# Distances and trace-back of an alignment in one block, by pieces and halves, and products of zeros on TensorE during the norms of five stages

## The diff under test

The 18 products of zeros in the first stage go. A tile `nothing` of zeros is set once, at the start, and TensorE multiplies it with itself into an unused bank: 2 products of 512 columns after each output projection of the attentions, 8 ahead of the transposes of the cross-attention, 7 in the router, 8 during the first norm of the mamba stage and 16 of 256 columns at the start of its passes, 8 in the alignment and 12 in the feed-forward.

In the alignment the distances are transposed, multiplied, rooted and refined piece by piece with another order of instructions, and GpSimd makes the refinement of the last two pieces. The trace-back moves into the block of the distances as a class, and the separate wait for all stored costs goes. It takes the costs in two bands (lanes 0 to 5, then 6 and 7), makes `enter` on VectorE, does the scans and lookups in halves of 256 columns with a carried column between them, and splits the scan of `start`. The copy of the core's own rows moves behind the last product's inputs.

```diff
-WARM = 18
...
-                pe.wait_ge(nothing_set, 1)
-                for _ in range(WARM):
-                    pe.matmul(bank[:, 7, :], nothing[:, 0:P], nothing[:], start=True, stop=True)
...
+FILL = 8
+def fill(pe, chip, n=FILL):
+    nothing = chip.early.nothing
+    for _ in range(n):
+        pe.matmul(chip.bank[:, 7, :], nothing[:, 0:P], nothing[:], start=True, stop=True)
...
             if early:
                 early.tensor(pe)
+            fill(pe, chip, 2)
...
             def _(pe):
+                fill(pe, chip)
                 feature_major(pe, chip, xn, t_done, ln.ready)
...
+        fill(pe, self.chip, FILL - 1)
         feature_major(pe, self.chip, self.u, s["t_done"], self.ln.ready)
...
+        self.nothing = sb("nothing", [P, S], BF16)
...
+        g.memset(self.nothing[:], 0.0).then_inc(self.made, 1)
...
                     first.vector(v)
+                @block.tensor
+                def _(pe):
+                    fill(pe, chip)
...
             def _(pe):
+                nothing = self.chip.early.nothing
+                for _ in range(2 * FILL):
+                    pe.matmul(self.half(NARROW, 0), nothing[:, 0:P], nothing[:, 0:CH], start=True, stop=True)
...
+BANDS = (range(0, 6), range(6, NC))
+BAND = BANDS[1].start * CW
+HALVES = 2
+HALF = S // HALVES
...
-        distances(chip, c, root, dist, cost, here_cost, above, dist_here, costs)
-        trace_back(chip, c, here_cost, above)
-
-
...
-                sp.wait_ge(s["big_set"], 7)
+                sp.wait_ge(s["big_set"], 2)
                 for lane in range(NC):
-                    sp.wait_ge(s["dist"], lane * DPIECES // NC + 1)
+                    piece = lane * DPIECES // NC
+                    if piece < 2:
+                        sp.wait_ge(s["dist"], piece + 1)
+                    else:
+                        sp.wait_ge(s["dist_g"], piece - 1)
                     sp.dma_start(dist[lane:lane + 1, DELAY * lane:DELAY * lane + CTX, :],
-                                 root[:, 0, lane * CW:(lane + 1) * CW]).then_inc(dist_here[lane], 16)
+                                 root[:, lane * CW:(lane + 1) * CW]).then_inc(dist_here[lane], 16)
+                sp.wait_ge(s["edge_set"], 5)
                 costs.sync(sp)
...
+                g.wait_ge(ln.ready, NT)
+                g.memset(cost[:, 0, :], BIG).then_inc(s["edge_set"], 1)
+                g.memset(cost[:, 1:, 0], BIG).then_inc(s["edge_set"], 1)
+                g.memset(cost[:, 1:, CW], BIG).then_inc(s["edge_set"], 1)
+                g.memset(above[:], BIG).then_inc(s["edge_set"], 1)
+                g.memset(here_cost[:, 0:1], BIG).then_inc(s["edge_set"], 1)
+                for n in range(2, DPIECES):
+                    at = n - 1
+                    g.wait_ge(s["squared"], n + 1)
+                    g.tensor_tensor(err[:, cols(n)], d2[:, cols(n)], err[:, cols(n)], ALU.subtract)\
+                        .then_inc(s["missed_g"], 1)
+                    g.wait_ge(s["missed_g"], at)
+                    g.tensor_tensor(err[:, cols(n)], err[:, cols(n)], inv[:, cols(n)], ALU.mult)\
+                        .then_inc(s["weighted_g"], 1)
+                    g.wait_ge(s["weighted_g"], at)
+                    g.tensor_scalar(err[:, cols(n)], err[:, cols(n)], 0.5, None, ALU.mult).then_inc(s["halved_g"], 1)
+                    g.wait_ge(s["halved_g"], at)
+                    g.tensor_tensor(root[:, cols(n)], root[:, cols(n)], err[:, cols(n)], ALU.add)\
+                        .then_inc(s["dist_g"], 1)
+                back.pool(g)
...
+                pe.transpose(bank[:, 4, 0:CTX], c[:, 0, :], chip.ident[0:CTX, 0:CTX]).then_inc(s["ct_done"], 1)
+                fill(pe, chip)
+                for n in range(DPIECES):
+                    pe.wait_ge(ln.ready, n + 1)
+                    pe.transpose(bank[:, TURNED[n], 0:P], xn[:, n, :], chip.ident[:]).then_inc(s["t_done"], 1)
                 pe.wait_ge(s["ones_set"], 1)
                 pe.wait_ge(s["ct_ready"], 1)
                 for n in range(DPIECES):
+                    out = bank[0:CTX, 1 + n, 0:P]
+                    pe.wait_ge(s["xnt_ready"], n + 1)
+                    pe.matmul(out, ct[:], xnt[:, cols(n)], start=True, stop=False)
+                    pe.wait_ge(s["sq_ready"], n + 1)
+                    pe.matmul(out, ones[:], sq[:, cols(n)], start=False, stop=True).then_inc(s["prod"], 1)
+                back.tensor(pe)
...
+                def near(n):
+                    a.wait_ge(s["safed"], n + 1)
+                    a.activation(log[:, cols(n)], safe[:, cols(n)], ACT.Ln).then_inc(s["logd"], 1)
+                    a.wait_ge(s["logd"], n + 1)
+                    a.activation(inv[:, cols(n)], log[:, cols(n)], ACT.Exp, scale=-0.5).then_inc(s["invd"], 1)
+                def square(n):
+                    a.wait_ge(s["rooted"], n + 1)
+                    a.activation(err[:, cols(n)], root[:, cols(n)], ACT.Square).then_inc(s["squared"], 1)
                 a.wait_ge(s["ct_done"], 1)
+                a.activation(ct[:], bank[:, 4, 0:CTX], ACT.Copy, scale=-2.0).then_inc(s["ct_ready"], 1)
                 ln.scalar(a)
                 for n in range(DPIECES):
+                    a.wait_ge(s["t_done"], n + 1)
+                    a.activation(xnt[:, cols(n)], bank[:, TURNED[n], 0:P], ACT.Copy).then_inc(s["xnt_ready"], 1)
+                    a.activation(sq[:, cols(n)], bank[:, TURNED[n], 0:P], ACT.Square).then_inc(s["sq_ready"], 1)
+                near(0)
+                near(1)
+                square(0)
+                near(2)
+                square(1)
+                near(3)
+                square(2)
+                square(3)
                 costs.scalar(a)
+                back.scalar(a)
...
+                def guarded(n):
+                    v.wait_ge(s["prod"], n + 1)
+                    v.tensor_scalar(d2[:, cols(n)], bank[0:CTX, 1 + n, 0:P], cc[:], 0.0, ALU.add, ALU.max)\
+                        .then_inc(s["d2d"], 1)
+                    v.wait_ge(s["d2d"], n + 1)
+                    v.tensor_scalar(safe[:, cols(n)], d2[:, cols(n)], 1e-18, None, ALU.max).then_inc(s["safed"], 1)
+                def rough(n):
+                    v.wait_ge(s["invd"], n + 1)
+                    v.tensor_tensor(root[:, cols(n)], d2[:, cols(n)], inv[:, cols(n)], ALU.mult)\
+                        .then_inc(s["rooted"], 1)
+                def miss(n):
+                    v.wait_ge(s["squared"], n + 1)
+                    v.tensor_tensor(err[:, cols(n)], d2[:, cols(n)], err[:, cols(n)], ALU.subtract)\
+                        .then_inc(s["missed"], 1)
+                def weight(n):
+                    v.wait_ge(s["missed"], n + 1)
+                    v.tensor_tensor(err[:, cols(n)], err[:, cols(n)], inv[:, cols(n)], ALU.mult)\
+                        .then_inc(s["weighted"], 1)
+                def mend(n):
+                    v.wait_ge(s["weighted"], n + 1)
+                    v.scalar_tensor_tensor(root[:, cols(n)], err[:, cols(n)], 0.5, root[:, cols(n)],
+                                           ALU.mult, ALU.add).then_inc(s["dist"], 1)
+                v.tensor_tensor(csq[:], c[:, 0, :], c[:, 0, :], ALU.mult).then_inc(s["csqd"], 1)
                 v.wait_ge(s["csqd"], 1)
                 v.tensor_reduce(cc[:], csq[:], AX.X, ALU.add).then_inc(s["ccd"], 1)
                 ln.vector(v)
                 v.wait_ge(s["ccd"], 1)
+                guarded(0)
+                guarded(1)
+                rough(0)
+                guarded(2)
+                miss(0)
+                rough(1)
+                weight(0)
+                guarded(3)
+                mend(0)
+                miss(1)
+                rough(2)
+                weight(1)
+                mend(1)
+                rough(3)
+                v.wait_ge(s["edge_set"], 3)
                 costs.vector(v)
+                back.vector(v)
...
-        sp.wait_ge(self.s["stored"], 2 * 16 * NC * len(PIECES))
+    def wait_band(self, eng, n):
+        eng.wait_ge(self.stored[n], 2 * 16 * len(BANDS[n]) * len(PIECES))
...
+    def own_rows(self, v):
+        chip, s = self.chip, self.s
...
+    def looked_up(self, n, half):
+        at = self.chip.bank[0:CTX, 3 + 2 * n + half, :]
+        return at[:, 0:HALF], at[:, HALF:2 * HALF]
+    def turn_off(self, eng, chain, first, end, done):
+        column = self.chip.early.column[0:CTX, first:end]
+        diag, leave, enter = (t[:, first:end] for t in (self.diag, self.leave, self.enter))
+        up, up_left = self.above[:, 1 + first:1 + end], self.above[:, first:end]
+        chain.at += 1
+        eng.tensor_tensor(diag, up_left, up, ALU.is_le).then_inc(chain.done, 1)
+        chain.do(eng.tensor_tensor(leave, up, up_left, ALU.min))
+        chain.at += 1
+        eng.tensor_tensor(enter, column, diag, ALU.subtract).then_inc(chain.done, 1)
+        chain.do(eng.tensor_tensor(leave, leave, self.here_cost[:, first:end], ALU.is_le))
```

(144 more changed lines are left out.)

204 lines of the change are left out of this document (32 added, 172 removed).

## The computation

```python
x = x + self_attention(layernorm(x))
x = x + cross_attention(layernorm(x), ctx)
x = x + experts(layernorm(x))            # router, two of the experts, shared experts
x = x + mamba(layernorm(x))              # 4 layers
x = x + align(ctx, layernorm(x))
x = x + ternary_ffn(layernorm(x))

def align(small, large):                 # 77 x 128, 512 x 128
    D = sqrt(max(|small|^2 + |large|^2 - 2 small @ large.T, 0))
    R = dtw_cost(D)                      # R[i,j] = D[i,j] + min(R[i-1,j], R[i,j-1], R[i-1,j-1])
    i, j, valid = backtrack(R)           # from the last cell, the cheapest of three neighbours
    return zeros(512, 128).at[j].add(small[i] * valid)
```

## Baseline

| | |
|---|---|
| time, median of 3 runs | 630.78 us (629.0 to 642.64) |
| the profiled execution's own time | 630.04 us |
| its span, slowest of 8 cores | 628.2 us (cores 620.9 to 628.2) |
| busy share of the span | PE 62%, VectorE 76%, ScalarE 49%, GpSimd 45% |
| granted TensorE clock, mean by core | 0.794 to 0.811 of full |
| alignment | about 502 to 609 us of the span |
| ternary feed-forward | about 609 to 628 us |

### Its profile

One profiled execution on the slowest core, in us unless ns is written; L12 is line 12 of the kernel. 1 busy time (PEld: TensorE's weight loads), 2 busy tenths in 40 slices (PEclk: granted clock), 3 DMA queues, 4 the chain that ended last, 5 costly groups with the idle time before them and its releaser, 6 DMA issues. The chain is left out here.

```text
span 628.2 us, 6854 instructions; the slowest of 8 cores (620.9 to 628.2 us)
## 1 busy us (share of the span) xinstructions
PE 386.8 (62%) x1568; PEld 239.2 (38%) x1568; DVE 476.6 (76%) x1241; ACT 309.7 (49%) x695; POOL 280.8 (45%) x165
## 2 busy tenths in 40 slices
PE   7399898595966079676777768787875530000323
PEld 3188687274444044433444353444442220000111
DVE  5588797486580786989788987989799569998555
ACT  1477784243234648586857768585855130000011
POOL 6403600430230287696968688696969010001000
PEclk9699799698897579889978999788888855555555
DMA  4693000000000715226160616215170000000000
GB/s 106 174 282 113 3 2 1 1 1 1 1 0 3 220 48 160 110 53 218 24 246 0 200 71 180 90 66 204 18 252 1 0 4 7 9 7 7 0 1 9
DMA packets 24588, 45.42 MB, mean 72 GB/s; under 512 B 8042, under 2 KB 14307, under 8 KB 24419
## 3 DMA queue, kind: packets, MB, share of 16 engines
q1 hardware_dynamic: 22723, 43.84, 22.3%
q10 hardware_dynamic: 1824, 1.14, 0.9%
HBM read 42.49 MB, written 0.39 MB: 68 GB/s over the span
## 5 line engine op out<-in xcount | busy, mean ns | idle before, releaser
L1639 POOL TENSOR_TENSOR m_read<-m_state,m_c_rep 128x1024 f32<-128x1024 f32 x62 | 144.6, 2351 | 22.7 <-DVE m_state L1609 7.5
L1528 PE MATMUL bank<-m_read,ident 128*128 128x512 f32 x256 | 129.0, 656 | 24.3 <-POOL m_read L1639 24.3
L1560 ACT ACTIVATE bank<-bank,w_a 128x256 f32<-128x256 f32 (+1 forms) x256 | 101.6, 453 | 25.0 <-DVE m_state L1609 16.7
L1582 POOL TENSOR_TENSOR m_inp<-m_u_kept,m_b_rep 128x1024 f32<-128x1024 f32 x32 | 75.1, 2348 | 62.1 <-DMA m_b_rep<-m_rows 29.1
L1609 DVE TENSOR_TENSOR_SCAN m_state<-bank,m_state,m_inp 128x256 f32<-128x256 f32 x128 | 84.9, 729 | 9.6 <-ACT bank L1560 8.7
L1600 DVE TENSOR_TENSOR_SCAN m_state<-bank,m_inp 128x512 f32<-128x512 f32 x64 | 74.4, 1207 | 17.5 <-ACT bank L1560 17.2
L1528 PEld LDWEIGHTS bank<-m_read,ident 128*128 128x128 f32 x256 | 53.1, 215 | 86.5 <-issue 54.7
L562 ACT ACTIVATE s_prob<-bank,s_shift 128x512 f32<-128x512 f32 x64 | 43.9, 687 | 14.7 <-DVE s_shift L486 14.6
L479 DVE TENSOR_REDUCE s_top<-bank 128x1 f32<-128x512 f32 x64 | 43.9, 685 | 6.7 <-PE bank L429 5.8
L2244 PE MATMUL bank<-db_follow,db_below 77*77 77x512 f16 x2 | 1.3, 633 | 72.1 <-DVE db_follow L2187 70.1
L460 PE MATMUL bank<-s_probt,s_vpad 128*128 128x128 f32 x320 | 42.9, 283 | 0.0
(11 more groups left out here) (430 smaller groups left out, 771.1 us busy)
## 6 DMA issues: line engine op xcount, KB each, us to landing
m_b_rep<-m_rows SPq DMA_DIRECT2D x32, 512.0 KB, 8.1
m_c_rep<-m_rows SPq DMA_DIRECT2D x32, 512.0 KB, 10.3
w_taps<-in_mb_conv SPq DMA_DIRECT2D x1, 2048.0 KB
w_in_w<-in_mb_in SPq DMA_DIRECT2D x1, 1024.0 KB
s_k<-kparts SPq DMA_DIRECT2D x6, 128.0 KB, 2.4
w_out_w<-in_mb_out SPq DMA_DIRECT2D x1, 512.0 KB
s_q<-qparts SPq DMA_DIRECT2D x3, 128.0 KB, 2.3
s_q<-qparts ACTq DMA_DIRECT2D x3, 128.0 KB, 3.6
```

Of the source, the lines that this page charges most:

```text
L1528: done = pe.matmul(self.chip.bank[:, SUM, :], self.chip.ident[:], m.read[:, q % READS, n % PAIR].rearrange("p c t -> p (c t)"), start=(n = ...
L1560: last = a.activation(self.half(DECAY + at % DECAYS, c)[:, first:], step_of(m, k)[:, c, first:], ACT.Exp, scale=m.w.a[:, k // CHUNKS, c, n ...
L1582: return eng.tensor_tensor(lanes(m.inp[:, q % INPUTS]), u.unsqueeze(1).broadcast_to([P, PAIR, NCH, CH]), over_channels(m.b_rep, p), ALU.mult)
L1639: return eng.tensor_tensor(m.read[:, q % READS], lanes(m.state[:, p]), over_channels(m.c_rep, p), ALU.mult)
```

## On the chip

Run time went down by 1.5%.

| | before | changed |
|---|---|---|
| time, median | 631.53 us (629.0 to 642.64, 4 runs) | 620.54 us (620.28 to 621.01, 4 runs) |
| ratio | | 0.9845, 95% interval 0.9817 to 0.9872 |
| the profiled execution's own time | 630.04 us | 621.01 us |
| its span, slowest of 8 cores | 628.2 us | 619.2 us (cores 613.1 to 619.2) |
| busy share of the span | PE 62%, VectorE 76%, ScalarE 49%, GpSimd 45% | PE 63%, VectorE 77%, ScalarE 50%, GpSimd 46% |

The changed kernel is faster by 1.3 to 1.8%; the ratio makes it about 9.8 us, where the two medians differ by 11.0.

The account below looks back on a forecast made before the run. Bound by chains, not a full engine: stages wait for norms, TensorE then runs at half clock, and the alignment is one VectorE chain with DMA waits. 6.2 - 2 + 7.5 - 1, about 11 us off about 630: 618.8 us, range 612.5 to 625.5.

Parts of the forecast that it names:

- The first cost step by pieces: Alignment: with distances handled by pieces, first issue near 511 and first step near 513.5 instead of 517.38; 3.5 to 4 us gained.
- The trace-back by bands and halves: Alignment, behind the 91 steps: early first band, lookups behind the other half's scans, no block boundary; 3.5 to 4 us gained.
- What GpSimd's refinement gives back: Alignment: GpSimd's refinement runs beside the first cost steps and was to lose perhaps 1 us.
- The first stage's loss: First stage without its zeros: its two first product pairs go to about 2 us each, losing about 2 us.
- zeros in the idle time of a norm keep the clock up for the work behind it: Later stages: zeros filling the idle time keep TensorE's clock, 0.50 after a norm, up; 6.2 us gained.
- cross-attention: Projection, transposes and first scores at the kept-up clock: about 2 us saved.
- router and experts: Router at the kept-up clock: about 1.2 us saved.
- mamba's front: First pass of mamba at the kept-up clock: about 2.3 us saved.
- feed-forward: Feed-forward at the kept-up clock: about 0.7 us saved.
- the 3.4 forecast: First pass of mamba: the convolution products, 5.73 us before, would take about 3.4 us.
- 6.2 - 2 + 7.5 - 1: Later zeros' gain, first stage's loss, gain at the alignment's two waits, GpSimd's refinement cost: about 11 us off.

## Review

### Why the sum came out, and which step of it did not

**The main cause is the new order of the alignment.** With it alone, and with the zeros as before, the kernel took 625.89 us instead of 631.57, ratio 0.9899 (0.9872 to 0.9926), about 6.4 of the 9.8 us by the ratio; the alignment itself went from 106.8 to 100.7 us. The products of zeros, alone with the old alignment, gave 0.9943 (0.9925 to 0.9960), about 3.6 us. The two ratios multiply to 0.9843, and the whole change measured 0.9845.

**The first cost step by pieces** was reckoned at 3.5 to 4 us. It came 3.5 us earlier: 11.43 us behind the norm's first statistics instead of 14.93. Almost all of that is the earlier first issue of the distances (8.84 us instead of 11.99). But about 0.5 of it belongs to the eight products of zeros in the alignment, which the forecast put at nothing: with the new order and no zeros behind the first stage it was 11.89 us, and with the zeros and the old order 14.43. The new order itself gave 3.0, a little less than forecast.

**The trace-back by bands and halves** was reckoned at 3.5 to 4 us as well, and gave 3.45: from the last cost step to the first hop 15.46 us before, 12.01 after. More than half, 2.1 us on the slowest cores, is the wait ahead of its first operation (2.95 to 0.83 us). The lost block boundary, the first band and the moved copy of the core's own rows could each have had a part in it; they were not varied apart. The rest is behind that. The operation of 1.63 us is down to 0.55; before, one of the same form took 0.68 us without a GpSimd operation beside it, so most of the difference is GpSimd's. But VectorE makes `enter` itself now, in 0.55 and 0.29 us, so this move alone gave little. With the halves, VectorE no longer waits for the lookups, where it had stood idle 1.17 us before the second.

**What GpSimd's refinement gives back** was put at about 1 us and measured 0.5: the 91 steps went from 56.55 to 57.09 us. The rows show only the first steps stretched: on the slowest core the first two scans took 0.40 and 0.56 us beside GpSimd and the others 0.34, and the first four steps took 3.13 us where they had taken 2.60. The Trainium skill ("SBUF — State Buffer", section "Who interferes with whom") says that an instruction of VectorE with two inputs in SBUF contends with one of GpSimd that reads SBUF; the trace agrees: the stretched scans read three tiles, beside a GpSimd operation that reads two. A scan that began at 513.30 us, ahead of the GpSimd operation of 513.46, kept its 0.34.

**The first stage's loss** was put at about 2 us and measured 1.7 to 1.9. Its first two product pairs took 2.05 and 1.65 us without zeros ahead of them, and 1.10 and 1.02 when the 18 were put back.

**The step that failed: that zeros in the idle time of a norm keep the clock up for the work behind it.** The forecast gave the later stages 6.2 us for that. Their zeros gave 2.1 us in the stage lengths of the changed kernel against the kernel before, and 3.9 where the new alignment and the first stage's 18 products are on both sides and only the later zeros differ:

| stage | forecast gain | measured, changed against before | measured, later zeros alone |
|---|---|---|---|
| cross-attention | 2 us | 1.3 | 1.9 |
| router and experts | 1.2 | -0.2 | 0.5 |
| mamba's front | 2.3 | 0.5 | 1.0 |
| feed-forward | 0.7 | 0.5 | 0.5 |

The 0.5 of the router hangs on two cores whose granted clock stood at 0.81 for part of that stage in the kernel without the zeros; on the other six there is no gain. So the forecast came near in the cross-attention and the feed-forward, and failed in the router and mamba.

What a full clock is worth was about right, for the router even too low; but on most cores the fall of the clock was only put off. In the cross-attention the zeros held it at 1.00 through the norm and the transposes, and then it fell to 0.50 in the first real products or just ahead of them, which come in short groups with waits between them. On two cores, the slowest among them, it fell ahead of the query projection, which took 2.07 to 2.08 us as before; on five the projection took 1.12 to 1.13 us and the clock fell at the first scores. On the one core where it did not fall there, the stage took 38.8 us instead of 41.4, more than the 2 us forecast. In the router the twelve products with `w_wr` took 7.8 us with the zeros and 7.2 before, mean of eight cores, and 5.40 where the clock stayed up.

With 13 and 28 products instead of 7, 8 and 16, the clock stayed at 1.00 on six of eight cores through mamba's convolution products, and its front took 27.9 us instead of 29.6 before; these products came to 3.72 us, near the 3.4 forecast, which the changed kernel reached on one core only (5.41 on the others). On three cores the router's stage came to 29.2 us, 31.6 to 32.6 on the same three before. In the cross-attention even that moved the fall only into the first scores, on the cores where it had come ahead of the projection, and the stage gained nothing (40.6 us against 40.3). That the number of zeros ahead of a stage decides how far into it the clock holds is shown by these runs; what in the real products lets it fall was not varied.

**What made the total come near was in part luck.** The forecast's terms, 6.2 - 2 + 7.5 - 1, add up to 10.7 us; its 618.8 us lies 1.3 below what that sum gives from 630.78, which is 620.1. Measured were 620.54 us and 9.8 us of gain. The alignment's net of 6.5 us came as 6.3 and the first stage's 2 as 1.7, but with the 2.1 of the later zeros that makes 6.7 us only. The mean of the eight cores in the profiled executions drops by 7.9, mostly since the rest of mamba, which the change leaves alone, was 1.0 us shorter. The time counts the slowest core, and that one dropped by 9.0, since the cores of the kernel before stood further apart (628.2 against a mean of 624.4 us, then 619.2 against 616.5). No run traced these 2 to 3 us to the change. They stand where the forecast had the missing gain of the zeros.

**Left open**: the kernel with the zeros alone was faster by 3.6 us in time and 3.1 in mean core span, but its profiled execution shows a gain of only 0.7 us in the stages where zeros came or went. That execution was longer than the others of that kernel by some 2 us. Its mamba stage behind the front was the longest of all traced kernels (281.8 us, 280.1 to 281.1 in the others), but without a second trace the place of the 2 us stays open.

### What to carry to other kernels

A chain that waits for its last piece can be shortened at both ends: send the first piece before the others are refined, and take up the first band of results while the last is still on its way; here the two ends gave 3.0 and about 3.5 us, and the trace of before had nearly the size of both. Dummy products in an idle gap are worth only what the clock behind the gap makes of them: look at the granted clock in the products that follow, core by core, since it is there that the gain is made or lost. And judge parts of some 2 us by the mean of all cores' spans and by stage lengths, as the slowest core alone hides them.

### What the hardware showed that was not expected

- At the very start the profile's clock record is no guide. Without zeros the first products of the first stage ran at half their speed (2.05 us for the pair, 1.10 with zeros) though the record says 1.00 there; the durations show the clock. The Trainium skill ("TensorE: Matmul & The Clock Gate", section "Part 1: The HAM clock gate (the "warmup" mystery)") has the engine start throttled until it has worked, and these durations agree.
- A granted clock of 0.81, with falls to 0.50 in between, stood on two cores of one die from about 164 to about 324 us (cores 4 and 5 with the new alignment alone, 6 and 7 with 13 and 28 products of zeros), while the other two cores of that die reached 1.00 in the same stretch. With 13 and 28 products, mamba's front took 28.8 us on those two cores and 27.6 on the other six, and its sixteen convolution products 4.49 us instead of 3.72.
- Cores that execute the same program part in where the clock falls: with the same zeros the cross-attention took 38.8 us on one core and 41.8 on another.
